# Moving the low part of the squares one group earlier on VectorE, and the squares' pass one group later on TensorE

## The diff under test

The low part of the squares is issued on VectorE behind the products of the second item after layer 0's item, `(1, c, 3)`, and no longer behind those of the third, `(1, c+1, 0)`. On TensorE the pass over the squares leaves the layer-0 item and stands behind all passes of the item that follows it, `(1, c, 2)`. ScalarE's order is unchanged.

```diff
--- before.py
+++ after.py
@@ -496,8 +496,8 @@
                     place_products(item)
                 if item == (1, 0, 1):
                     square_weights()
-                if ORDER[n - 3][0] == 0 and ORDER[n - 3][1] > 1:
-                    low_squares(ORDER[n - 3][1])
+                if ORDER[n - 2][0] == 0 and ORDER[n - 2][1] > 1:
+                    low_squares(ORDER[n - 2][1])
                 if (layer, i) == (1, 2) and c > 0:
                     sums1(c - 1)
             if in_place[ORDER[-1]]:
@@ -621,11 +621,12 @@
                     last = nc.tensor.matmul(bank(item), wh[3], zl[:, slot(item), 3], start=False, stop=closes)
                 if last:
                     last.then_inc(group_done, 1)
-                if layer == 0:
-                    pe.wait_ge(sq_ready, c - 1)
-                    if c == 2:
-                        pe.wait_ge(wsq_ready, 2)
-                    nc.tensor.matmul(bank(item), wsq[:], sq[:], start=False, stop=True).then_inc(layer0_done, 1)
+
+            def squares(c):
+                pe.wait_ge(sq_ready, c - 1)
+                if c == 2:
+                    pe.wait_ge(wsq_ready, 2)
+                nc.tensor.matmul(bank0(c), wsq[:], sq[:], start=False, stop=True).then_inc(layer0_done, 1)
 
             pe.wait_ge(zeros_ready, 1)
             for _ in range(WARM_UP):
@@ -637,10 +638,12 @@
             pick_p()
             head_layer0(1, range(2, 4)).then_inc(group_done, 1)
             head_squares(1)
-            for item in ORDER[2:]:
+            for n, item in enumerate(ORDER[2:], 2):
                 wait_bank(item)
                 floats(item, highs(item))
                 lows(item)
+                if ORDER[n - 1][0] == 0 and ORDER[n - 1][1] > 1:
+                    squares(ORDER[n - 1][1])
 
 
 def kernel(r_inputs, L0_rec_W0, L0_rec_b0, L0_rec_W1, L0_rec_b1):
```

## The computation

```python
def _cin_forward(inputs, Ws, bs):
    x0 = h = inputs
    for i in range(2):
        z = einsum('bhd,bmd->bhmd', h, x0).reshape(batch, H * M, dim)
        out = relu(einsum('bcd,oc->bod', z, Ws[i]) + bs[i][None, :, None])
        if i == 0:
            h = out[:, :64, :]            # goes on to layer 1
            finals.append(out[:, 64:, :])
        else:
            finals.append(out)            # 128 rows
    return sum(concatenate(finals, axis=1), axis=-1)
```

## Baseline

| | |
|---|---|
| time, median of 3 runs | 288.6 us |
| lowest and highest | 269.91, 293.52 us |
| profiled execution, its own time | 269.91 us |
| span of the slowest core in it | 268.1 us |
| spans of all cores | 267.0 to 268.1 us |
| mean granted TensorE clock | 0.985 to 0.987 on every core |
| TensorE busy | 256.4 us (96%) |
| VectorE busy | 230.9 us (86%) |
| ScalarE busy | 234.4 us (87%) |
| GpSimd busy | 234.5 us (87%) |

### Its profile

One profiled execution on the slowest core, in us unless ns is written; L12 is line 12 of the kernel. 1 busy time (PEld: TensorE's weight loads), 2 busy tenths in 40 slices (PEclk: granted clock), 3 DMA queues, 4 the chain that ended last, 5 costly groups with the idle time before them and its releaser, 6 DMA issues.

```text
span 268.1 us, 3088 instructions; the slowest of 8 cores (267.0 to 268.1 us)
## 1 busy us (share of the span) xinstructions
PE 256.4 (96%) x911; PEld 172.6 (64%) x911; DVE 230.9 (86%) x205; ACT 234.4 (87%) x486; POOL 234.5 (87%) x84
## 2 busy tenths in 40 slices
PE   7499889999999999999999999999999999999994
PEld 2244447676775858576675858677675858677772
DVE  1329988899999999999999999999999999987951
ACT  1367999999999998999899998999899999988921
POOL 1243799999999999999999999999999999998980
PEclk9779999999999999999999999999999999999999
DMA  6970757567371847547382847548382756042000
GB/s 138 303 248 11 160 194 161 193 133 221 77 221 69 183 159 161 193 105 230 86 199 88 184 169 161 191 95 221 99 205 89 165 189 138 19 103 63 0 0 10
DMA packets 12563, 37.76 MB, mean 141 GB/s; under 512 B 1410, under 2 KB 1986, under 8 KB 10754
## 3 DMA queue, kind: packets, MB, share of 16 engines
q1 hardware_dynamic: 12386, 37.27, 52.1%
q0 software_dynamic: 80, 0.13, 0.3%
q10 hardware_dynamic: 80, 0.16, 0.3%
HBM read 21.73 MB, written 0.10 MB: 81 GB/s over the span
## 4 chain that ended last, share of the span: by engine, by line
PE 60%; ACT 19%; DVE 12%; issue 5%; DMA 3%; ACTq 0%; DVEq 0%
PE out L599 16%; PE out L586 11%; PE out L585 11%; PE out L618 11%; ACT zh L289 7%; DVE z L457 6%; ACT out L307 5%; DMA p_sb<-fields 3%; PE out L621 2%; PE out L605 2%; PE out L604 2%; ACT p_ps L319 2%; PE out L529 2%; ACT zh L292 2%; ACT r L325 2%
## 5 line engine op out<-in xcount | busy, mean ns | idle before, releaser
L393 POOL TENSOR_TENSOR zl<-z,zh 128x1536 fp32r<-128x1536 f32 (+2 forms) x70 | 223.9, 3228 | 10.7 <-ACT zh L289 9.3
L457 DVE TENSOR_TENSOR z<-p_ps,q_sb 128x1536 f32<-128x1536 f32 (+1 forms) x63 | 121.6, 1931 | 7.8 <-PE out L599 5.5
L289 ACT ACTIVATE zh<-z 128x1536 fp32r<-128x1536 f32 (+2 forms) x70 | 95.3, 1370 | 8.5 <-DVE z L457 8.5
L585 PE MATMUL out<-zh,w1h 128*128 128x512 f32 x185 | 73.5, 397 | 0.0
L586 PE MATMUL out<-zh,w1l 128*128 128x512 f32 x185 | 73.1, 395 | 0.0
L618 PE MATMUL out<-zl,w1h 128*128 128x512 f32 x185 | 61.4, 439 | 0.7 <-POOL zl L393 0.7
L618 PEld LDWEIGHTS out<-zl,w1h 128*128 128x128 f32 x185 | 34.7, 188 | 17.5 <-issue 9.1
L599 PE MATMUL out<-z,w0f 128*128 128x512 f32 x98 | 44.3, 592 | 0.0
L586 PEld LDWEIGHTS out<-zh,w1l 128*128 128x128 f32 x185 | 34.8, 188 | 8.5 <-issue 0.2
L585 PEld LDWEIGHTS out<-zh,w1h 128*128 128x128 f32 x185 | 34.8, 188 | 8.4 <-issue 0.3
L307 ACT ACTIVATE out<-out,small_sb 64x64 f32<-64x64 f32 x128 | 35.0, 273 | 0.4
(11 more groups left out here) (62 smaller groups left out, 203.2 us busy)
## 6 DMA issues: line engine op xcount, KB each, us to landing
q_sb<-spread SPq DMA_DIRECT2D x14, 1280.0 KB, 9.2
p_sb<-h SPq DMA_DIRECT2D x60, 256.0 KB, 4.4
w1f<-w SPq DMA_DIRECT2D x4, 256.0 KB, 10.3
q_sb<-spread SPq DMA_DIRECT2D x1, 768.0 KB, 8.5
q_sb<-spread SPq DMA_DIRECT2D x1, 512.0 KB, 9.2
p_sb<-w SPq DMA_DIRECT2D x2, 128.0 KB, 7.0
p_sb<-w SPq DMA_DIRECT2D x1, 256.0 KB, 6.8
p_sb<-picks ACTq DMA_DIRECT2D x1, 160.0 KB, 4.1
```

The costliest lines, as they stand in the source:

```text
L289: nc.scalar.activation(zh[:, slot(item), some], z[:, slot(item), some], ACT.Copy).then_inc(zh_ready, 1)
L393: nc.gpsimd.tensor_tensor(zl[:, slot(item), some], z[:, slot(item), some], zh[:, slot(item), some].bitcast(F32), ALU.subtract).then_inc(zl ...
L457: nc.vector.tensor_tensor(z[:, slot(item), 0:n], p.unsqueeze(1).to_broadcast([P, n, N]), q[:, 0:n], ALU.mult).then_inc(z_ready, 1)
L585: nc.tensor.matmul(bank(item), wh[j], zh[:, slot(item), j], start=opens(item, j), stop=False)
```

## Timing with the edit

New time over old: 1.1077, so slower.

The changed kernel takes 298.94 us (median of 4 runs, 298.74 to 299.16). The ratio to the kernel before is 1.1077, with a 95% interval of 1.1051 to 1.1104: 11% slower. The ratio is taken against the two fast runs of the kernel before, 269.83 and 269.91 us; its two others, 288.60 and 293.52 us, were slow ones and are left out.

The account below looks back on a forecast made before the run. TensorE sets the pace at about 15.1 us a chunk, with VectorE nearly as full; VectorE's stall makes it 16.5 us. The loss of 14 x 1.25 = 17 us, less 1.5 us of removed waits, gives 285 us, range 275 to 291.

Parts of the forecast that it names:

- what is removed is little: TensorE's idle time before the squares' pass, 2.5 us in all; 1 to 2 us may lie on the path, mostly in first chunks.
- VectorE stands at the head of its queue for ScalarE's square: VectorE reaches the low part at about 125.2, the square is ready at 127.2; a wait in each of 14 chunks.
- the size of that stall: VectorE ahead of the squares' low part: about 1.9 us a chunk, time it used before for the next products.
- whether the square could come earlier: ScalarE's square cannot come much earlier than 127.2: gapless work precedes it, with roundings that need VectorE's own last products.
- the forecast's own stall and period: VectorE's 14.6 us of work plus 1.9 us of stall: 16.5 us a chunk against 15.1, or 1.4 us more.
- the credit for waits that fall away: VectorE's wait for TensorE, about 0.5 us a chunk, was not counted as its work; 1.5 us of removed waits came off.
- milder early chunks: Early chunks, where VectorE waits more for TensorE, lose somewhat less; the sum takes 1.25 us for each of 14 chunks.
- The strongest way to the other side: ScalarE's relieved queue readies the square sooner, VectorE's stall falls into existing TensorE waits: 268.5 us; within 2% had chance 0.09.

## Afterwards

### Why the prediction was wrong

The forecast was 285 us with a range of 275 to 291; the kernel takes 298.94 us. The direction was right, and so was the engine that stalls. Two terms of the sum were mis-sized, both the same way: the stall of VectorE in a chunk, and what was taken off for waits that fall away. The loss, 29 us, was nearly twice the one forecast.

**The main cause.** The squares' low part on VectorE now stands ahead of the products on which ScalarE's next rounding waits, while its own input is the last instruction of ScalarE's chunk. ScalarE's whole queue of a chunk (15.1 us in the chunk from 142.57 to 157.69 us, about 0.5 us less in those without a second rounding for layer 0) and then 2.48 us of VectorE's work (low part and next products) run one after the other: 17.1 to 17.6 us a chunk, 17.30 on average, where it was 15.18. With VectorE's part of the change alone the kernel took 299.43 us, as much as with both parts; with the whole change and only ScalarE's square put ahead of its rounding, it took 273.93 us.

**Right: what is removed is little.** The prediction gave TensorE's removed waits for the squares 1 to 2 us. With TensorE's later pass alone the kernel took 267.69 us, 2.2 us or 0.8% less than before, so the gain is there when VectorE's order is left. In the full change it is not to be had: the pace is set by ScalarE and VectorE, and TensorE stood 23.5 us both with the pass early (waiting for the squares) and with it late (waiting for GpSimd's low parts).

**Right in kind: VectorE stands at the head of its queue for ScalarE's square, in each of 14 chunks.** The waits show 14 of them.

**Wrong: the size of that stall, taken as 1.9 us.** It measured 36.5 us in 14 waits, 2.6 us each on average, which is 10 us more over the run. The 1.9 us was read off one chunk of the trace before, on the times that ScalarE's instructions had there. The prediction asked whether the square could come earlier, and not whether it could come later. But ScalarE had almost no room: before the change it stood only 8.5 us in the whole run for VectorE's products. Once it has to stand 2.48 us in each chunk, it falls behind, meets VectorE's products late, and VectorE waits longer. In one chunk of the kernel after, the square's way to VectorE began 0.6 us after the products that feed it: they ended at 133.46 us and ScalarE rounded them from 134.05 us, behind a relu. What was missing is a sum for ScalarE's turn: its own work of a chunk, 14.6 to 15.1 us, and 2.48 us of waiting for VectorE. It gives 17.1 to 17.6 us, which is what the trace shows, and all its terms could be read before the change. The waits of the kernel before that bear on this error and the next:

```profile
ACT zh L289 <- DVE z L457: 8.5, 13, 1.4
...
DVE z L457 <- PE out L599: 5.5, 10, 0.7
...
DVE z L457 <- PE out L605: 1.5, 6, 0.3
```

That this is the reason, and not a longer fixed chain, shows when six of ScalarE's eight row sums of a chunk are left out, none of which is near the square: the stall fell to 1.93 us in 12 of the 14 chunks, the period to 16.5 us and the time to 289.11 us. With room on ScalarE the forecast's own stall and period came out, 1.9 us and 16.5 us a chunk, but not its time: 14 chunks of 1.4 us more on 269.9 us are 289.5 us, and it said 285. The rest is the second error.

**Wrong: the credit for waits that fall away.** The sum turned 14 x 1.9 = 26.6 us of stall into 15.5 us of loss, so it took off 11 us, for VectorE's waits on TensorE, for milder early chunks (1.25 us in place of 1.4, and 14 x 1.25 = 17.5 written as 17) and for TensorE's removed waits. The measured loss of 29.3 us of span against 36.5 us of stall leaves 7 us. VectorE's waits for TensorE ahead of its products (5.5 and 1.5 us before) are indeed gone; its other waits and its work changed by under 2 us in all. The early chunks were not milder, with stalls of 2.95 and 2.61 us in the first two, and TensorE's own waits must not be taken off where TensorE has stopped setting the pace. The two errors, 10 and 4 us, make up the 14 us between forecast and result.

**The strongest way to the other side did not come.** It was that the later pace relieves ScalarE, so that its square is ready sooner. ScalarE's waits for VectorE's products rose from 8.5 to 38.5 us, but 35.3 us of it lie right behind the square, in 14 waits, and from the first square to the last none lies ahead of one: it is idle time at the wrong place in the queue.

**How the page after misleads.** GpSimd has 74% of the chain that ended last, and TensorE waited 23.5 us for it. But GpSimd itself waited 37.0 us for ScalarE. It had 70% of the chain too in the kernel with ScalarE's square put earlier, 25 us faster, and only 7% with VectorE's part of the change alone, which took 299.43 us; there ScalarE had 54%. The Trainium skill, in Perfetto Trace Analysis, section Optimization Strategies, says: "When the matmul engine is idle waiting for other engines to finish their work, optimize those engines that are blocking the critical path to keep the matmul engine going." The runs agree if the wait is followed to its source: what gave the time back was ScalarE's order, and the work of GpSimd, for which TensorE waited, was the same.

### What to carry to other kernels

When an instruction is moved ahead in one engine's queue, ask which instruction of the other engine feeds it, and whether that engine then waits for something that stands behind the moved one. If so, the two queues form a loop, and its period is the feeding engine's whole work of a round and the few instructions on the other side; add those up for each nearly full engine, and do not take a stall from where the feeder happened to be in the old trace. Where the feeding engine has room, the other engine's own round sets the pace: with ScalarE's work cut by 1.7 us a chunk it was VectorE's 14.6 us and a stall of 1.93 us. The cure here was to issue the feeder earlier in its own queue, so that the feeding engine has work left while the other takes its turn. It gave back 25 of the 29 us without a change of work, but not all: at 273.93 us the kernel is still 1.4% slower than before.

### What was not expected of the hardware

Nothing new of the hardware was needed to explain the result. The hand-offs themselves cost little: in one chunk of the kernel after, ScalarE's square ended at 140.09 us and VectorE's low part began at 140.12, and VectorE's products ended at 142.53 us and ScalarE's rounding began at 142.57, so 0.03 to 0.04 us each. The loss is serialised work, not the price of the semaphores. The Trainium skill, in Perfetto Trace Analysis, section "Per-instruction lifecycle: what the profiler-reported window actually captures", says that an instruction of these two engines is shown from the start of its execution to the acknowledged write, and that the semaphore's way lies outside. The trace fits this: the 0.03 to 0.04 us are what it leaves between the two.
